# TensorE's work around the contractions placed anew over the 32 slots of a batch

**Profiler page.** The page is one execution under the profiler, slowest core; times in us unless marked ns, Lnnn a source line. Parts: engine busy times, 40 slices in busy tenths (PEclk is TensorE's granted clock), DMA queues, the critical chain, the costliest instruction groups (busy, mean ns, idle before and its releaser), DMA issues. The chain is left out here.

```text
span 2542.1 us, 47106 instructions
## 1 busy us (share of the span) xinstructions
PE 2156.9 (85%) x20428; PEld 833.8 (33%) x20428; DVE 1819.7 (72%) x2285; ACT 2059.5 (81%) x1492; POOL 2046.1 (80%) x600
## 2 busy tenths in 40 slices
PE   5547779899897989989898898989889898998887
PEld 1002323333332333333333333323333332333453
DVE  6696776877867687786768778676876867687332
ACT  6968988898988889898888988898898889889321
POOL 7978998797988879798887978888798888979100
PEclk8978989999999999999899998999999899999999
DMA  4000404122140412204041220404122040412250
GB/s 150 1 7 15 102 8 92 26 63 59 29 87 11 92 26 63 60 23 92 12 88 30 63 59 21 93 12 87 31 62 60 22 93 13 84 30 56 62 109 9
DMA packets 426190, 133.66 MB, mean 53 GB/s; under 512 B 400000, under 2 KB 417536, under 8 KB 425472
## 3 DMA queue, kind: packets, MB, share of 16 engines
q1 hardware_dynamic: 425984, 130.65, 23.4%
HBM read 83.96 MB, written 42.47 MB: 50 GB/s over the span
## 5 line engine op out<-in xcount | busy, mean ns | idle before, releaser
L469 POOL TENSOR_TENSOR zp<-dsub,pair 128x2048 f32<-128x2048 f32 (+1 forms) x384 | 1518.9, 3980 | 125.6 <-PE LD L899 113.5
L547 DVE SCALAR_TENSOR_TENSOR zv<-pair,relR,PA 128x992 f32<-128x992 f32 (+7 forms) x1008 | 1174.7, 1215 | 215.9 <-PE LB L899 213.4
L758 ACT ACTIVATE zp<-zp 128x1856 f32<-128x1856 f32 (+8 forms) x512 | 914.1, 1785 | 28.9 <-DVE w3t L692 15.7
L758 ACT ACTIVATE zv<-zv 128x1856 f32<-128x1856 f32 (+8 forms) x512 | 913.0, 1783 | 1.4 <-DVE zv L547 1.4
L899 PE MATMUL LD<-zp,ctr 128*32 128x496 f32 (+7 forms) x4032 | 543.1, 603 | 219.0 <-ACT zp L758 218.8
L899 PE MATMUL LB<-zv,ctr 128*32 128x496 f32 (+7 forms) x4032 | 546.6, 605 | 58.1 <-ACT zv L758 50.4
L469 POOL TENSOR_TENSOR zp<-pair,dsub 128x2048 f32<-128x2048 f32 x128 | 488.6, 3817 | 68.2 <-PE LD L899 68.2
L999 PE MATMUL W<-hid,h1t 128*128 128x512 f32 x512 | 252.9, 619 | 0.6 <-DVE hid L663 0.6
L763 ACT ACTIVATE th<-LD,bcol 128x512 f32<-128x512 f32 (+7 forms) x128 | 84.5, 660 | 207.0 <-PE LD L899 206.8
L999 PE MATMUL W<-hid,h2t 128*128 128x512 f32 x512 | 248.1, 616 | 0.0
L474 POOL TENSOR_TENSOR ve<-mv,epst 128x4 f32<-128x4 f32 x32 | 6.4, 199 | 293.1 <-DVE mv L635 293.1
(11 more groups left out here) (110 smaller groups left out, 1745.2 us busy)
## 6 DMA issues: line engine op xcount, KB each, us to landing
band<-band_scratch SPq DMA_DIRECT2D x128, 512.0 KB, 4.5
band_scratch<-ev SPq DMA_DIRECT2D x64, 512.0 KB, 3.8
band_scratch<-logit SPq DMA_DIRECT2D x4, 1152.0 KB, 13.0
xTp<-in_xT SPq DMA_DIRECT2D x16, 256.0 KB, 4.5
xTv<-gmax SPq DMA_DIRECT2D x256, 16.0 KB
xTv<-in_xT SPq DMA_DIRECT2D x16, 256.0 KB, 2.7
rows<-in_x SPq DMA_DIRECT2D x16, 256.0 KB, 4.0
out<-rows SPq DMA_DIRECT2D x16, 256.0 KB, 2.3
```

The costliest lines, as they stand in the source:

```text
L469: pool.tensor_tensor(o, first_in, second_in, ALU.subtract).then_inc(zp_ready, 1)
L547: ins = dve.scalar_tensor_tensor(out=z[:, i, :, 0:w], in0=pair_at(par, BOND, lag, [[T, 2], [1, w]]), scalar=relR[:, 63 - lag:64 - lag], in ...
L758: act.activation(z, z, ACT.Gelu, bias=0.0, scale=sign).then_inc(g_ready, 1)
```

**Old kernel.**

- time, median of 3 runs: 2539.93 us (2539.82 to 2541.53)
- profiled execution: 2543.77 us, span 2542.1 us, granted clock 0.948
- TensorE matmuls busy: 2156.9 us (85%)
- ScalarE busy: 2059.5 us (81%)
- GpSimd busy: 2046.1 us (80%)
- VectorE busy: 1819.7 us (72%)
- contractions (L899): 543.1 and 546.6 us
- hidden layers (L999): 252.9 and 248.1 us

**Computes.**

```python
disp_win, val_win = _windows(disp, 64), _windows(val, 64)        # the last 64 rows of each row
strain = disp_win - disp[:, :, :, None, :]
bond_act = gelu(strain @ W_strain + rel_emb @ W_pos)
bond_logits = (bond_act @ W_bond)[..., 0]
damage_act = gelu(strain @ W_dmg + b_dmg)
damage = sigmoid((damage_act @ W_dmg_out)[..., 0] + b_dmg_out[0])
weights = softmax(where(cmask, bond_logits - 10.0 * damage, -inf), axis=-1)
out = einsum('bntd,bntde->bnte', weights, val_win) @ W_cproj
x = layernorm(x + out)
h = silu(x @ w1 * s1) * (x @ w2 * s2)
h = gelu(h @ h1 * s); h = gelu(h @ h2 * s)
x = layernorm(x + h @ w3 * s3)
```

**Change tried.** It moves items to other slots on all engines. The two halves of a hidden-layer product, up to now in two neighbouring slots, come in one slot (PE_MLP_SECOND equals PE_MLP). The maximum chain goes from slots 5, 7 and 9 to 3, 5 and 8 and from the third shared bank to the fourth; the output projection goes from slot 6 to slot 0 and to the third bank. The exponential goes from slot 12 to 11, the transposes of the weights from one in a slot at 15 to 23 to two in a slot at 13 to 17, the banded products from slots 25 to 2 to slots 19 to 29, the MLP's start from slot 13 to 18. SyncE loads the rows for the residual of the batch in its attention stage, between the sixth and seventh read of the band, instead of one batch later ahead of the shifting transfers. Three waits that the order made unnecessary go, and one names another item.

```diff
--- before.py
+++ after.py
@@ -59,43 +59,40 @@
 STEP = NSLOT
 V1, V2, V3, V4 = NSLOT, 2 * NSLOT, 3 * NSLOT, 4 * NSLOT
 PE_MLP = {
-    "yT": V2 + 13, "gate0": V2 + 15, "up0": V2 + 15, "gate1": V2 + 17, "up1": V2 + 17, "gate2": V2 + 19,
-    "up2": V2 + 19, "gate3": V2 + 21, "up3": V2 + 21, "h1_0": V2 + 23, "h1_1": V2 + 25, "h1_2": V2 + 28,
-    "h1_3": V2 + 30, "h2_0": V3 + 1, "h2_1": V3 + 3, "h2_2": V3 + 5, "h2_3": V3 + 7, "mlpout": V3 + 9,
+    "yT": V2 + 18, "gate0": V2 + 19, "up0": V2 + 19, "gate1": V2 + 21, "up1": V2 + 21, "gate2": V2 + 23,
+    "up2": V2 + 23, "gate3": V2 + 25, "up3": V2 + 25, "h1_0": V2 + 27, "h1_1": V2 + 29, "h1_2": V2 + 31,
+    "h1_3": V3 + 1, "h2_0": V3 + 3, "h2_1": V3 + 5, "h2_2": V3 + 7, "h2_3": V3 + 9, "mlpout": V3 + 11,
 }
-PE_MLP_SECOND = {
-    "h1_0": V2 + 24, "h1_1": V2 + 26, "h1_2": V2 + 29, "h1_3": V2 + 31, "h2_0": V3 + 2, "h2_1": V3 + 4,
-    "h2_2": V3 + 6, "h2_3": V3 + 7, "mlpout": V3 + 10,
+PE_MLP_SECOND = {name: PE_MLP[name] for name in PE_MLP if name[0] == "h" or name == "mlpout"}
+PE_ATT = {
+    "cproj": V2 + 0, "maxT": V1 + 3, "maxTT": V1 + 5, "maxB": V1 + 8, "val0": V1 + 10, "ev0a": V1 + 13,
+    "ev0b": V1 + 13, "ev1a": V1 + 14, "ev1b": V1 + 14, "ev2a": V1 + 16, "ev2b": V1 + 16, "ev3a": V1 + 17,
+    "ev3b": V1 + 17, "val1": V1 + 20, "heads0": V1 + 19, "heads1": V1 + 25,
 }
-PE_ATT = {
-    "cproj": V2 + 6, "maxT": V1 + 5, "maxTT": V1 + 7, "maxB": V1 + 9, "val0": V1 + 13, "ev0a": V1 + 15,
-    "ev0b": V1 + 16, "ev1a": V1 + 17, "ev1b": V1 + 18, "ev2a": V1 + 19, "ev2b": V1 + 20, "ev3a": V1 + 21,
-    "ev3b": V1 + 23, "val1": V1 + 28, "heads0": V1 + 25, "heads1": V1 + 30,
-}
-
-PE_BLOCK = [V1 + 25, V1 + 26, V1 + 27, V1 + 28, V1 + 30, V1 + 31, V2 + 1, V2 + 2]
-PE_PROJ = [-STEP + 22, -STEP + 25, -STEP + 30, -STEP + 30]
+
+PE_BLOCK = [V1 + 19, V1 + 20, V1 + 21, V1 + 22, V1 + 25, V1 + 26, V1 + 28, V1 + 29]
+PE_PROJ = [-STEP + 24, -STEP + 27, -STEP + 28, -STEP + 28]
 BANK = {
     "yT": 1, "gate0": 0, "up0": 1, "gate1": 0, "up1": 1, "gate2": 0, "up2": 1, "gate3": 0, "up3": 1, "h1_0": 0,
-    "h1_1": 1, "h1_2": 0, "h1_3": 1, "h2_0": 0, "h2_1": 1, "h2_2": 0, "h2_3": 1, "mlpout": 0, "cproj": 3,
-    "maxT": 2, "maxTT": 2, "maxB": 2, "val0": 3, "val1": 3, "ev0a": 2, "ev0b": 3, "ev1a": 2, "ev1b": 3, "ev2a": 2,
-    "ev2b": 3, "ev3a": 2, "ev3b": 2, "heads0": 2, "heads1": 2,
+    "h1_1": 1, "h1_2": 0, "h1_3": 1, "h2_0": 0, "h2_1": 1, "h2_2": 0, "h2_3": 1, "mlpout": 0, "cproj": 2,
+    "maxT": 3, "maxTT": 3, "maxB": 3, "val0": 2, "val1": 3, "ev0a": 2, "ev0b": 3, "ev1a": 2, "ev1b": 3, "ev2a": 2,
+    "ev2b": 3, "ev3a": 2, "ev3b": 3, "heads0": 2, "heads1": 2,
 }
 ACT_AT = {
-    "tanh": [4 * g + 3 for g in range(NG)], "proj": [-STEP + 23, -STEP + 26], "copy_max": V1 + 8,
-    "exp": V1 + 12, "values": [V1 + 14, V1 + 29], "yT": V2 + 14, "gate": [V2 + 15, V2 + 17, V2 + 19, V2 + 21],
-    "h1": [V2 + 25, V2 + 27, V2 + 30, V3 + 0], "h2": [V3 + 3, V3 + 5, V3 + 7, V3 + 8],
+    "tanh": [4 * g + 3 for g in range(NG)], "proj": [-STEP + 25, -STEP + 27], "copy_max": V1 + 6,
+    "exp": V1 + 11, "values": [V1 + 11, V1 + 23], "yT": V2 + 18, "gate": [V2 + 19, V2 + 21, V2 + 23, V2 + 25],
+    "h1": [V2 + 28, V2 + 30, V3 + 0, V3 + 2], "h2": [V3 + 4, V3 + 6, V3 + 8, V3 + 10],
 }
 DVE_AT = {
     "combine": [4 * g + 6 for g in range(NG)],
     "group_max": [V1 + 3, V1 + 3, V1 + 3, V1 + 3, V1 + 4, V1 + 4, V1 + 4, V1 + 4],
-    "lag_max": V1 + 9, "subtract": [V1 + 13, V1 + 13, V1 + 13, V1 + 13, V1 + 14, V1 + 14, V1 + 14, V1 + 14],
-    "evict_a": [V1 + 19, V1 + 21, V1 + 23, V1 + 25], "evict_b": [V1 + 20, V1 + 22, V1 + 24, V1 + 27],
-    "normalise": [V1 + 31, V2 + 6], "residual": V2 + 10, "norm1": V2 + 13,
-    "gate": [V2 + 18, V2 + 20, V2 + 22, V2 + 24], "mlp_residual": V3 + 14, "norm2": V3 + 17, "copy_a": [0, 0],
-    "copy_d": [-STEP + 27, -STEP + 30],
+    "lag_max": V1 + 7, "subtract": [V1 + 12, V1 + 12, V1 + 12, V1 + 12, V1 + 13, V1 + 13, V1 + 13, V1 + 13],
+    "evict_a": [V1 + 16, V1 + 18, V1 + 20, V1 + 21], "evict_b": [V1 + 16, V1 + 18, V1 + 20, V1 + 21],
+    "normalise": [V1 + 26, V2 + 1], "residual": V2 + 5, "norm1": V2 + 8,
+    "gate": [V2 + 22, V2 + 24, V2 + 26, V2 + 28], "mlp_residual": V3 + 15, "norm2": V3 + 18, "copy_a": [0, 0],
+    "copy_d": [-STEP + 28, -STEP + 31],
 }
-POOL_AT = {"rstd1": V2 + 11, "rstd2": V3 + 14}
+POOL_AT = {"rstd1": V2 + 6, "rstd2": V3 + 15}
 
 PE_ORDER, PE_STAGE = {}, {}
 for _place, _table in enumerate((PE_MLP, PE_ATT)):
@@ -376,17 +373,12 @@
                     v["evicted"] = [(bank_use(b, f"ev{t}b") + 1) for t in range(TT)]
                     v["block"] = [(NB * b + k - 1) for k in range(NB)]
                     this_cols = (b * T)
-                if exists(it, 2):
-                    v["row"] = (it - 2)
                 if store:
                     v["normed2"] = (bank_use(it - store_stage, "mlpout") + 1)
                     v["out_row"] = (it - store_stage)
                 if nxt:
                     sp.wait_ge(proj_ready, v["made"])
                     sp.dma_start(xTp[:, :], x_cols(next_cols)).then_inc(xp_in, 16)
-                if exists(it, 2):
-                    wait(sp, out_done, 16 * (it - store_stage))
-                    sp.dma_start(rows[:, :, :], x_rows(x, v["row"])).then_inc(xr_in, 16)
                 if att:
                     if it == 1:
                         sp.wait_ge(scratch_zero, 64)
@@ -404,7 +396,11 @@
                     band_read(v, 0)
                     band_read(v, 1)
                     scratch_write(v, 3)
-                    for k in range(2, NB):
+                    for k in range(2, 6):
+                        band_read(v, k)
+                    wait(sp, out_done, 16 * (it - store_stage + 1))
+                    sp.dma_start(rows[:, :, :], x_rows(x, b)).then_inc(xr_in, 16)
+                    for k in range(6, NB):
                         band_read(v, k)
 
             iterations(body)
@@ -850,7 +846,7 @@
                         pe.wait_ge(xp_in, 16 * b)
                         pe.wait_ge(dsub_ready, 2 * b)
                         if b > 1:
-                            pe.wait_ge(w_free[BANK["ev2b"]], bank_use(b - 2, "ev2b") + 1)
+                            pe.wait_ge(w_free[BANK["val1"]], bank_use(b - 2, "val1") + 1)
                     else:
                         pe.wait_ge(zv_ready, NCH * b)
                 pe.matmul(bank, wpair[:, 2 * kind + half, :], xTp[:, :], start=True,
@@ -937,10 +933,6 @@
                 def value_rows(b, j):
                     name = f"val{j}"
                     pe.wait_ge(xv_in, 16 * (b + 1))
-                    if j == 0:
-                        pe.wait_ge(gmax_ready, b + 1)
-                    else:
-                        pe.wait_ge(dsub_ready, min(2 * b + 6, 2 * BATCHES))
                     w = free(b, name)
                     for i in range(4):
                         s0 = 64 * (4 * j + i) + 1
@@ -965,7 +957,6 @@
 
                 def output_projection(b):
                     pe.wait_ge(w_free[BANK["heads1"]], bank_use(b, "heads1") + 1)
-                    pe.wait_ge(gmax_ready, min(b + 2, BATCHES))
                     w = free(b, "cproj")
                     for a in range(TT):
                         mm = pe.matmul(w[:, P * a:P * a + P], t2[:, P * a:P * a + P], wcp[:, :], start=True, stop=True)
```

**Forecast.** No engine alone was taken to bound the kernel: in-order streams wait for each other. Per batch, +9 less 4 to 5 us gave about +4.3, times 14 steady batches +60 us: 2600 us, range 2535 to 2650.

**Effect.** Change in run time: +5.2%.

The changed kernel takes 2673.4 us (median of four runs, 2669.02 to 2674.19) against 2540.73 us before: a ratio of 1.0518, with a 95% interval of 1.0500 to 1.0537. It is slower by 5.2%.

A forecast was written before the change was run, and what follows sets the result against it.

The forecast's parts named there:

- a stall of some 7 us: TensorE at slot 3, before the first matmul on the shifted maxima: waits some 7 us for the sixteen transfers.
- some 2 us of contractions at the lower clock behind it: After the slot 3 stall, contractions run in 1.86 us instead of about 1.04, perhaps 2 us more.
- The work that it counted for the time before the stall, 16 us: TensorE before slot 3's maxima: seven contraction groups, two whole products and the output projection, 16 us against 23.1 us.
- a forecast 9: Added time per batch from the early maximum chain: some 7 us of stall plus perhaps 2 us of slower contractions.
- The forecast's price for this: Slow contractions after a gap of that size: 1.86 us instead of about 1.04, perhaps 2 us more a batch.
- +9 less 4 to 5: Sum per batch: early chain's added time less the removed time, about +4.3 us.
- the 14 steady batches that were counted: Multiplier of the per-batch sum: about +4.3 us for each of 14 steady batches, +60 us.
- a forecast of 4 to 5: Removed per batch: shorter stretch without two hidden-layer products, plus a little of the exponential's wait filled, 4 to 5 us.
- nearly 3 us were forecast: Stretch between two tanhs losing two hidden-layer products of 3.70 us each: from 18.5 to ScalarE's own 15.6 us.
- The part that was to come from TensorE's wait while ScalarE does the exponential: TensorE's 6.1 us wait at the exponential: a little of it is filled by the MLP's last product.
- Nothing later in the batch gives that back: After TensorE's slot 3 stall of some 7 us: no later part of the batch recovers the lost time.

**Why the prediction was right in direction and too small.**

Forecast were 2600 us, in a range of 2535 to 2650; measured were 2673.4 us against 2540.7.

**The main cause: the maximum chain was moved two slots earlier on TensorE, but what feeds it wasn't.** (The chain takes the softmax's maxima from VectorE by sixteen shifting transfers to transposes on TensorE.) TensorE's transposes of the shifted maxima wait 7.39 us a batch, where they waited 0.27 us before, for sixteen transfers that start 11 us after the last combination of logits and hold their queue for 10.66 us. With the chain put back to its old slots the changed kernel took 2577.5 us, 96 us less; with the chain alone moved early in the kernel before, that kernel rose from 2541.7 to 2666.7 us; with eight of the sixteen transfers left out, the wait fell to 2.04 us and the time to 2571.5 us. The forecast had this: a stall of some 7 us, and some 2 us of contractions at the lower clock behind it. The work that it counted for the time before the stall, 16 us, is what the trace shows (the last combination of logits at 1243.48 us, TensorE's last contraction ahead of the wait done at 1259.20). The stretch of four slots in which it lies grew from 17.87 to 26.82 us, by 8.95 us for a forecast 9.

On the length of the transfers the Trainium skill bears: its page "DMA: Bandwidth & Descriptors", section "Rules for kernel authors", says that transfers under 64 KB are mostly overhead and that many small ones should be joined into a larger one. The trace agrees as far as it goes: sixteen of 16 KB held the queue for 10.66 us and eight for 5.32 us, which halves number and bytes alike, but one transfer of 256 KB, as many bytes as the sixteen, held it for 0.35 us right behind them in the changed kernel:

```profile
1267.73 0.35 SPq L388 DMA_DIRECT2D xTv<-in_xT  x1
```

So the bytes alone don't set it. That one copies another source in another shape; joining the sixteen wasn't run.

On the clock, the traces show the contraction of eight matmuls at 1.91 us with a granted clock of 0.50, right after the wait, and at about 1.05 us with a clock near 1 after that. The forecast's price for this came from a contraction of 1.86 us behind a wait of 6.12 us in the kernel before; there the clock was low already ahead of the wait (last section), so that row doesn't show what such a wait does to the clock, but its price held here. The Trainium skill's page "TensorE: Matmul & The Clock Gate", section "What's actually happening", says that the throttled state is the default and activity releases it. The trace agrees so far: the clock came back only after TensorE had worked without a gap through the stretch from 1266.59 to 1271.00 us at 0.50.

**The step that failed: the sum had no term for the other items that lost their lead.** The forecast added up to "+9 less 4 to 5" us a batch and took the rest of the new layout to be a gain only. But ScalarE's copies of the second damage projection and of the transposed y now stand in the same slot as TensorE's work that they read, where before there was one slot between. The first of them makes ScalarE wait 4.53 us, and then TensorE 2.39 us for the GELU behind it. With one slot of lead given back to both, and the chain still early, the kernel took 2602.1 us, 71 us less (4.7 us a batch). The forecast fell short by 73 us. That the two are so near is partly chance: other terms were off both ways, as the next paragraphs tell, and 13 us of the loss lie outside the 14 steady batches that were counted. (From the first tanh of the last batch to the end pass 310.4 us, before 297.0 us, by the tanh rows of the traces.)

**The gain was forecast near its size, but came in good part from elsewhere.** With the chain at its old slots and both leads given back, all the rest of the change took 2508.5 us against 2540.1 before, or 145.43 against 148.79 us a batch: 3.4 us gained, for a forecast of 4 to 5. Of these, slots 23 to 26, where nearly 3 us were forecast (18.5 to 15.6 us), gave 1.6 us (18.53 to 16.94; 16.15 in the changed kernel itself). The part that was to come from TensorE's wait while ScalarE does the exponential, filled by the MLP's last product, did not come: the wait went from 6.12 to 4.71 us in the changed kernel, but with the chain put back it was 5.95 us, and the contraction behind it is slow in all three. The stretch stayed at 22.5 us (22.40 before) and rose to 23.58 us with chain and leads put back. The rest of the gain is in stretches that the forecast didn't name (slots 31 to 2, 3 to 6, 15 to 18 and 27 to 30, 0.9 to 1.6 us each), while slots 7 to 14 and 19 to 22 took longer, so the near sum is in part luck. Of these rows the first is of the changed kernel, the second of the run with the chain put back:

```profile
1310.03 1.85 PE L895 MATMUL LD<-zp,ctr 128*32 128x488 f32 x8 [4.71 <-ACT zp L754]
1262.71 1.85 PE L895 MATMUL LD<-zp,ctr 128*32 128x488 f32 x8 [5.95 <-ACT zp L754]
```

**"Nothing later in the batch gives that back" failed too.** With the chain put back, the stall's own stretch fell by 10.3 us, but the later stretches rose by 4.3 us together (slots 7 to 10 by 2.2 us), so the early chain cost 6.0 us a batch net where the forecast had 9. Part is the chain's second transpose, 0.60 us, which the early chain takes out of slots 7 to 10; how the rest comes about wasn't isolated.

Put together, a batch goes from 148.79 us to 145.43 (2508.5 us) by all the rest of the change, to 151.05 (2577.5 us) by the two lost leads, and to 157.05 (2673.4 us) by the early chain. The two losses together are 165 us, of which the rest of the change gave 32 back. Which of the other moves make the gain wasn't run one by one. What the chain costs hangs on the layout around it: 6.0 us a batch here, 6.9 us with the leads given back, 8.9 us in the kernel before.

**What to carry to other kernels.**

When an item is moved in an in-order stream, go back along its inputs and ask when each is there by the trace, not only whether its slot still comes after the producer's: an earlier consumer of an input that comes no earlier is a stall, unless other work stands ahead of it. Count every pair of producer and consumer on two engines whose distance in slots shrinks, also those beside the headline of the change: two copies that went from one slot to none cost 71 us here. Where a change bundles many moves, put back each that shows a wait of its own before judging the idea; what was left of this change without the two losses was 1.2% faster than the kernel before.

**What was not expected of the hardware.**

The clock fell without one long wait. In the kernel before, TensorE's contraction ahead of the 6.12 us wait at the exponential took 1.86 us already, at a granted clock of 0.50. What came before it were idle times of 1.77 and 0.70 us with one contraction between them, which still ran at full speed:

```profile
1244.25 1.02 PE L899 MATMUL LD<-zp,ctr 128*32 128x488 f32 x8 [1.77 <-ACT zp L758]
1245.97 1.86 PE L899 MATMUL LB<-zv,ctr 128*32 128x488 f32 x8 [0.70 <-ACT zv L758]
1245.97:1247.83 1.86, 1.85 (x8) 0.20 (x8) 1.79 (x9) 1.85 (x2) 0.00 (x0) 0.50 0.00 0
```

In the changed kernel the clock was still 1.00 through the first part of the 4.71 us wait there (from 1305.30 to 1309.00 us) and fell inside it, and the contractions behind it (1310 to 1316 us) ran at 0.50. So a wait made a quarter shorter there still brought slow contractions with it.
